# The last expert mixture of a four-stage network: all experts for every row, against rows sorted by their expert through DRAM

## The edit

The last stage is no longer `moe_phase` but a new function, `routed_phase`, written out without loops, in two passes with a plan between them.

Pass A, 16 steps, one for each sequence: load the rows, statistics, normalise (now on ScalarE), transposes, router, greatest logit and its sigmoid. VectorE marks each row's one expert (`choose`); five matmuls against a triangle and against ones (`orders`) count, for each row, the earlier rows of the same expert; `places` turns that into a row number in a DRAM table `region`, in which each expert has a stretch of its own. Four indirect DMAs from GpSimd (one for each 128 rows, one row number per partition) write the 512 rows there, each row of 260 numbers: 256 of x, then minus mean times scale, the scale (inverse deviation times sigmoid), the row's token number, and a zero. The experts' weights are loaded and split once, after steps 2 and 4.

`plan`: VectorE computes from the counts how many blocks of 512 rows each expert needs, and for each of NBLK = 16 + 8 - 1 = 23 blocks its expert and its first row. SyncE reads the eight end rows into registers and writes a blank block behind each expert's rows, so that the last block of an expert is filled up; blocks that are not needed read blank rows. Blank rows carry token numbers beyond the last row, which the final DMA leaves out.

Pass B, always 23 blocks: SyncE loads a block from `region` (the address from a register, four slots), ScalarE scales and shifts the rows (`scaled`), TensorE transposes, the rows are split, and one expert is computed: `gate_up` is 24 matmuls of 256 columns and `down` 12 of 256 columns; the rows are stationary and the weights are the moving operand, whose address comes from a register that TensorE loads for each block (`value_load`). Then silu, product, four transposes of the hidden rows, the split, `down`, the sum with x (`add_rows`), and four indirect DMAs from GpSimd that write the rows to their places in the output. `xT_ps`, `xT_hl`, `gu_ps`, `h_hl` and `y_ps` have one buffer each. The tables made on the host (`ffn1_layout`) hold token numbers, levels and the triangle. The core of the diff:

```diff
...
+REGION = NSEQ * SEQ + SEQ
+ROW = D + 4
+MEAN, SCALE, TOKEN = D, D + 1, D + 2
...
+def routed_phase(nc, name, src, dst, wgu_d, wd_d, gate_d, tables_d, blank_d, half_d, ident_d):
...
+    NBLK = NSEQ + E - 1
+    SLOTS = 4
...
+    region = nc.dram_tensor(f"{name}_region", [E * REGION + SEQ, ROW], F32, kind="Internal").ap()
+    blocks_v = lambda row: region[row].rearrange("(p t) w -> p t w", t=T)
...
+            load(0)
+            for to, fr in ((half, half_d), (ident, ident_d), (gate, gate_d), (tables, tables_d), (blank, blank_d.rearrange("p (t w) -> p t w", w=ROW))):
+                sp.dma_start(to[:], fr).then_inc(tables_in, 16)
+            load(1)
+            load(2)
+            load(3)
+            sp.dma_start(wgu_raw[:], wgu_d.rearrange("p e c i -> p (e c i)")).then_inc(weights_in, 16)
+            sp.dma_start(wd_raw[:], wd_d.rearrange("p e d -> p (e d)")).then_inc(weights_in, 16)
+            sp.wait_ge(tables_in, 16 * TABLES)
+            sp.dma_start(blocks_v(slice(E * REGION, E * REGION + SEQ)), blank[:]).then_inc(blanked, 16)
+            for it in range(SLOTS, NSEQ):
+                load(it)
+            sp.wait_ge(plan_ready, 1)
+            for e in range(E):
+                end = sp.value_load(end_i[0:1, e:e + 1], min_val=0, max_val=E * REGION - SEQ)
+                sp.dma_start(blocks_v(bass.ds(end, SEQ)), blank[:]).then_inc(blanked, 16)
+            sp.wait_ge(blanked, 16 * (E + 1))
+            for k in range(SLOTS):
+                sp.wait_ge(scattered[k], NSEQ // SLOTS * 16 * T)
+            for b in range(NBLK):
+                k = b % SLOTS
+                begin = sp.value_load(start_i[0:1, b:b + 1], min_val=0, max_val=E * REGION)
+                after(sp, result_ready, b - SLOTS + 1)
+                sp.dma_start(rows[:, k], blocks_v(bass.ds(begin, SEQ))).then_inc(row_loaded[k], 16)
+            for k in range(2):
+                sp.wait_ge(written[k], (NBLK + 1 - k) // 2 * 16 * T)
...
+            def inverse_deviations(it):
+                k = it % SLOTS
+                pool.wait_ge(var_ready, it + 1)
+                after(pool, row_ready, it - SLOTS + 1)
+                order.link(nc.gpsimd.tensor_tensor(var[:], mv[:, k, :, 1], eps[:], ALU.add))
+                nc.gpsimd.tensor_tensor(rstd[:, k], var[:], half[:], ALU.pow).then_inc(rstd_ready, 1)
+            def scatter(it):
+                k = it % SLOTS
+                pool.wait_ge(row_ready, it + 1)
+                for t in range(T):
+                    nc.gpsimd.indirect_dma_start(region, bass.IndirectOffsetOnAxis(ap=place_i[:, k, t:t + 1], axis=0), rows[:, k, t, :], None).then_inc(scattered[k], 16)
+            inverse_deviations(0)
+            for it in range(NSEQ):
+                if it + 1 < NSEQ:
+                    inverse_deviations(it + 1)
+                scatter(it)
+            for b in range(NBLK):
+                k = b % 2
+                pool.wait_ge(result_ready, b + 1)
+                for t in range(T):
+                    nc.gpsimd.indirect_dma_start(dst, bass.IndirectOffsetOnAxis(ap=token_i[:, k, t:t + 1], axis=0), result[:, k, t, :], None,
+                                                 bounds_check=NSEQ * SEQ - 1, oob_is_err=False).then_inc(written[k], 16)
...
+            normalise(0)
+            evacuate(0)
+            for it in range(NSEQ):
+                if it + 1 < NSEQ:
+                    normalise(it + 1)
+                    evacuate(it + 1)
+                sigmoid(it)
+                if it == 2:
+                    split_hi()
+            def scaled(b):
+                k = b % SLOTS
+                act.wait_ge(row_loaded[k], (b // SLOTS + 1) * 16)
+                after(act, bT_in_psum, b)
+                for t in range(T):
+                    last = nc.scalar.activation(xn[:, t], rows[:, k, t, 0:D], ACT.Identity, scale=rows[:, k, t, SCALE:SCALE + 1], bias=rows[:, k, t, MEAN:MEAN + 1])
+                last.then_inc(xs_ready, 1)
...
+            scaled(0)
+            b_hi(0)
+            scaled(1)
+            for b in range(NBLK):
+                silu(b)
+                if b + 1 < NBLK:
+                    b_hi(b + 1)
+                h_hi(b)
+                if b + 2 < NBLK:
+                    scaled(b + 2)
...
+            def choose(it):
+                dve.wait_ge(logits_ready, it + 1)
+                after(dve, sig_ready, it - 1)
+                after(dve, order_ready, it - 1)
+                spread = lambda a: a.unsqueeze(2).to_broadcast([P, T, E])
+                link(nc.vector.tensor_copy(score[:], logits))
+                nc.vector.tensor_reduce(top[:, it % 2], score[:], AX.X, ALU.max).then_inc(top_ready, 1)
+                dve.wait_ge(top_ready, it + 1)
+                link(nc.vector.tensor_tensor(equal[:], score[:], spread(top[:, it % 2]), ALU.is_equal))
+                link(nc.vector.tensor_tensor(equal[:], equal[:], descending.unsqueeze(1).to_broadcast([P, T, E]), ALU.mult))
+                link(nc.vector.tensor_reduce(best[:], equal[:], AX.X, ALU.max))
+                nc.vector.tensor_tensor(chosen[:, it % 2], equal[:], spread(best[:]), ALU.is_equal).then_inc(chosen_ready, 1)
+            def places(it):
+                k = it % SLOTS
+                dve.wait_ge(order_ready, it + 1)
+                after(dve, scattered[k], it // SLOTS * 16 * T)
+                link(nc.vector.tensor_tensor(place[:], order_ps[:, 0:T], base[:].unsqueeze(1).to_broadcast([P, T, E]), ALU.add))
+                nc.vector.tensor_tensor(base[:], base[:], order_ps[:, T], ALU.add).then_inc(order_read, 1)
+                dve.wait_ge(order_read, it + 1)
+                dve.wait_ge(chosen_ready, it + 1)
+                link(nc.vector.tensor_tensor(place[:], place[:], chosen[:, it % 2], ALU.mult))
+                link(nc.vector.tensor_reduce(place_f[:], place[:], AX.X, ALU.add))
+                nc.vector.tensor_copy(place_i[:, k], place_f[:])
+                dve.wait_ge(sig_ready, it + 1)
+                column = lambda c: rows[:, k, :, c]
+                nc.vector.tensor_copy(column(TOKEN), token[:, it * T:(it + 1) * T])
+                link(nc.vector.tensor_tensor(column(SCALE), rstd[:, k], rw[:, it % 2], ALU.mult))
+                nc.vector.scalar_tensor_tensor(column(MEAN), mv[:, k, :, 0], -1.0, column(SCALE), ALU.mult, ALU.mult).then_inc(row_ready, 1)
...
+            shift_of(0)
+            stats_of(1)
+            for it in range(NSEQ):
+                if it + 1 < NSEQ:
+                    shift_of(it + 1)
+                choose(it)
+                if it + 2 < NSEQ:
+                    stats_of(it + 2)
+                places(it)
+                if it == 4:
+                    dve.wait_ge(hi_split, 1)
+                    nc.vector.tensor_tensor(wgu[1][:].rearrange("p e c i -> p (e c i)"), wgu_raw[:], wgu[0][:].bitcast(F32).rearrange("p e c i -> p (e c i)"), ALU.subtract)
+                    nc.vector.tensor_tensor(wd[1][:].rearrange("p e d -> p (e d)"), wd_raw[:], wd[0][:].bitcast(F32).rearrange("p e d -> p (e d)"), ALU.subtract).then_inc(lo_split, 1)
+            plan()
...
+            def add_rows(b):
+                k = b % SLOTS
+                dve.wait_ge(y_ready, b + 1)
+                after(dve, written[b % 2], b // 2 * 16 * T)
+                nc.vector.tensor_copy(token_i[:, b % 2], rows[:, k, :, TOKEN])
+                nc.vector.tensor_tensor(result[:, b % 2], y_ps[:], rows[:, k, :, 0:D], ALU.add).then_inc(result_ready, 1)
+            b_lo(0)
+            for b in range(NBLK):
+                times_up(b)
+                if b + 1 < NBLK:
+                    b_lo(b + 1)
+                h_lo(b)
+                if b:
+                    add_rows(b - 1)
+            add_rows(NBLK - 1)
...
+            def orders(it):
+                pe.wait_ge(chosen_ready, it + 1)
+                after(pe, order_read, it)
+                mine = chosen[:, it % 2]
+                nc.tensor.matmul(order_ps[:, 0:T], tri, mine, start=True, stop=False, skip_group_check=True)
+                for t in range(T):
+                    last = nc.tensor.matmul(order_ps[:, t + 1:T + 1], ones[:], mine[:, t].unsqueeze(1).to_broadcast([P, T - t, E]), start=False, stop=(t == T - 1), skip_group_check=True)
+                last.then_inc(order_ready, 1)
...
+            x_transposes(0)
+            for it in range(NSEQ):
+                router(it)
+                if it + 1 < NSEQ:
+                    x_transposes(it + 1)
+                orders(it)
...
+            def gate_up(b, e):
+                pe.wait_ge(blo_ready, b + 1)
+                after(pe, h_ready, b)
+                for t in range(T):
+                    tok = slice(t * P, (t + 1) * P)
+                    for c in range(DC):
+                        last = three(nc, gu_ps[:, t], [h[:, c, tok] for h in xT_hl], [w[:, bass.ds(e, 1), c].rearrange("p a i -> p (a i)") for w in wgu], c == 0, c == DC - 1)
+                last.then_inc(gu_ready, 1)
...
+            def down(b, e):
```

(23 more changed lines are left out.)

253 lines of the change are left out of this document (252 added, 1 removed).

## The computation

```python
x = x + _L1_ffn_ref(_layernorm(x, axis=-1), gate_w, w_gate, w_up, w_down)

def _L1_ffn_ref(hidden_states, gate_w, w_gate, w_up, w_down):   # H 256, I 128, E 8
    x = hidden_states.reshape(-1, h)
    logits = x @ gate_w.T
    top_v = jnp.max(logits, axis=-1)
    sel = jnp.argmax(logits, axis=-1)
    rw = jax.nn.sigmoid(top_v)
    for e in range(n_exp):
        mask = (sel == e).astype(x.dtype)
        xs = x * (rw * mask)[:, None]
        g = xs @ w_gate[e].T
        u = xs @ w_up[e].T
        out = out + u * jax.nn.silu(g) @ w_down[e].T
    return out
```

## The kernel as it stood

| what | value |
|---|---|
| median of three runs | 5747.0 us |
| the profiled execution, from its first to its last instruction | 5779.0 us |
| TensorE matmul busy | 4926.3 us, 85% of the span |
| VectorE, ScalarE, GpSimd busy | 3223.7, 2557.4, 2141.5 us |
| last stage, from its first DMA issue (5010.66) to the end | 768.3 us |
| busy in 5010 to 5779: TensorE, VectorE, ScalarE, GpSimd | 648.4, 508.1, 250.1, 24.7 us |
| DMA share in 5010 to 5779 | 0.08 |

### One profiled run, no edit

The page is one execution under the profiler, slowest core; times in us unless marked ns, Lnnn a source line. Parts: engine busy times, 40 slices in busy tenths (PEclk is TensorE's granted clock), DMA queues, the critical chain, the costliest instruction groups (busy, mean ns, idle before and its releaser), DMA issues. The chain is left out here.

```text
span 5779.0 us, 157090 instructions
## 1 busy us (share of the span) xinstructions
PE 4926.3 (85%) x63424; PEld 3754.5 (65%) x63424; DVE 3223.7 (56%) x7747; ACT 2557.4 (44%) x5523; POOL 2141.5 (37%) x2216
## 2 busy tenths in 40 slices
PE   4888988988997788885889989888888889788888
PEld 3666766766776677775666565666666666577777
DVE  3666666666666677775443343444444433366666
ACT  3444444444443333332554454555555544433333
POOL 4665665666563000000444444444455433300000
PEclk8999999999999899998997696989999877799999
DMA  2122212222211100001000000000000000000000
GB/s 84 45 51 60 55 48 64 55 48 64 54 44 43 44 21 17 22 22 58 4 16 7 2 9 8 9 9 9 16 9 9 9 8 4 34 23 22 22 22 22
DMA packets 143286, 169.27 MB, mean 29 GB/s; under 512 B 24976, under 2 KB 107792, under 8 KB 141072
## 3 DMA queue, kind: packets, MB, share of 16 engines
q1 hardware_dynamic: 142608, 159.64, 10.1%
HBM read 58.88 MB, written 33.55 MB: 16 GB/s over the span
## 5 line engine op out<-in xcount | busy, mean ns | idle before, releaser
L1561 POOL TENSOR_TENSOR c_prob<-c_prob,c_inv 128x512 f32<-128x512 f32 (+1 forms) x512 | 483.1, 949 | 958.2 <-DVE c_inv L1814 942.5
L1644 ACT ACTIVATE c_prob<-c_s_ps,c_nmax 128x256 f32<-128x256 f32 (+1 forms) x1024 | 451.9, 450 | 394.7 <-DVE c_nmax L1809 392.8
L1809 DVE TENSOR_REDUCE c_nmax<-c_s_ps 128x2 f32<-128x512 f32 (+1 forms) x512 | 317.6, 620 | 531.0 <-PE c_s_ps L2011 528.5
L2023 PE MATMUL c_t_ps<-c_ident,c_prob 128*128 128x128 f32 x1792 | 356.9, 323 | 14.0 <-POOL c_prob L1561 12.7
L847 POOL TENSOR_TENSOR a_swap<-a_swap,a_sin 128x512 f32<-128x512 f32 x128 | 171.4, 1339 | 435.5 <-DMA a_swap<-a_raw 435.5
L1655 ACT COPY c_pT<-c_t_ps 128x512 f32<-128x512 f32 (+1 forms) x512 | 275.4, 538 | 85.1 <-PE c_ab_ps L2041 71.7
L2011 PE MATMUL c_s_ps<-c_k,c_q 64*128 64x256 f32 (+1 forms) x1024 | 280.4, 358 | 0.0
L2023 PEld LDWEIGHTS c_t_ps<-c_ident,c_prob 128*128 128x128 f32 x1792 | 218.8, 159 | 90.2 <-issue 32.3
L211 POOL TENSOR_TENSOR b_var<-b_mv,b_eps 128x4 f32<-128x4 f32 x16 | 8.5, 532 | 701.4 <-DVE b_mv L303 701.4
L71 PE MATMUL a_w_ps<-a_xT_hi,a_wqk_hi 128*128 128x512 f32 x512 | 237.4, 464 | 32.2 <-DVE a_tmp L988 28.1
L71 PE MATMUL b_y_ps<-b_wd_hi,b_h_hi 128*128 128x256 f32 x576 | 177.1, 308 | 97.5 <-DVE b_acc L405 47.0
(11 more groups left out here) (335 smaller groups left out, 15918.6 us busy)
## 6 DMA issues: line engine op xcount, KB each, us to landing
a_swap<-a_raw SPq DMA_DIRECT2D x1024, 64.0 KB, 2.0
a_x_ln<-x SPq DMA_DIRECT2D x128, 64.0 KB
a_acc<-x SPq DMA_DIRECT2D x64, 128.0 KB
after_attn<-a_acc SPq DMA_DIRECT2D x64, 128.0 KB, 2.3
b_x_in<-after_attn SPq DMA_DIRECT2D x16, 512.0 KB, 4.6
after_ffn<-b_acc SPq DMA_DIRECT2D x16, 512.0 KB, 3.2
c_x_in<-after_ffn SPq DMA_DIRECT2D x16, 512.0 KB, 4.9
after_attn<-c_res SPq DMA_DIRECT2D x16, 512.0 KB, 4.6
```

The costliest lines, as they stand in the source:

```text
L1561: nc.gpsimd.tensor_tensor(p, p, inv[:, n % 4].unsqueeze(2).to_broadcast([P, 2, KB])[:, :, keys_of(i)], ALU.mult).then_inc(norm_ready, 1)
L1644: last = nc.scalar.activation(prob[:, n % 4, h, keys_of(i)], s_ps[:, n % 2, h, keys_of(i)], ACT.Exp, bias=nmax[:, n % 4, h:h + 1], accum_o ...
L1809: nc.vector.tensor_reduce(nmax[:, n % 4], s_ps[:, n % 2, :, keys_of(i)], AX.X, ALU.max, negate=True).then_inc(max_ready, 1)
L2023: last = nc.tensor.transpose(t_ps[:, n % 2, h, b], prob[:, n % 4, h, b * P:(b + 1) * P], ident[:])
```

## On the chip

The edit saved 4.4% of the run time.

The changed kernel takes 5522.7 us (median of four runs, 5484.8 to 5547.5) where the kernel before takes 5759.2 in the same comparison (four runs, 5746.0 to 5782.1): the recorded ratio is 0.9556, 95% interval 0.9485 to 0.9628 (the quotient of the two medians, 0.9589, lies inside it). So it is faster by 236 us. The forecast was 286 us less, 5461 us. Runs more than 1.5% above the fastest of the same kernel are left out of the ratios and medians given from here on.

What follows compares the result with a forecast made beforehand. TensorE, computing eight experts per row, bounds the last stage, with waits on VectorE on top. Head 23, pass A 209, bridge 28.7 and pass B 221.5 make 482 for 768.3 us, 286 less: 5461 us, range 5370 to 5610.

Steps and rivals of the forecast that it cites:

- S: Price of one indirect DMA on GpSimd, with its dispatch: taken as 1.2 us, from the power's 1.01.
- rivals 3 and 4: GpSimd: 3, slower, at S = 2.8 total 5612 us, chance 0.20; 4, its queue is the stage, loses from S = 3.7, 0.06.
- Pass A, one step: Serial chain through GpSimd, VectorE, ScalarE and TensorE at the lower clock: 9.42 + 4S = 14.2 us.
- 7.3 us, lies beside the scatters: Pass A: VectorE's split of the weights, 6144 columns, is covered by the scatters; otherwise it costs 7.3 us once.
- Head and bridge: Stretch before pass A's repeated steps, 23 us, and stretch from pass A to pass B's first work, 28.7 us.
- Pass B, one block: Chain from one `gate_up` to the next: 9.0 us, plus 0.3 for registers, 9.3; 22 of them 204.6.
- The transposes: Pass B, TensorE's transposes of the next block's rows on the path: 0.87 us at full clock.
- rival 1: Pass B: clock stays low, TensorE's 4.1 us on the path become 8.0, 86 us more, total 5547; chance 0.15.
- Rival 2: Pass B: weight addresses from registers set TensorE's pace, 40 us more, total 5501; chance 0.07.
- Tail: After pass B's 22 distances: last `gate_up` 2.8 us plus 14.1 from silu through four scatters to landing 3.2.
- The distance to the median: Profiled execution, 5779.0 us, stands 32.0 above the median; keeping that distance gives 5747.0 - 286 = 5461.

Runs made afterwards that it cites:

- The filled pause: Changed kernel plus 16 unread matmuls of 256 columns in TensorE's pause behind pass B's hidden transposes; last stage 507.2 us against 518.0.
- one line on GpSimd: Changed kernel with the inverse deviation computed two steps ahead in pass A instead of one; last stage 430.1 us against 518.0, whole 5406.4.

## Review

### Why the prediction was right, and where its sum was off

**What bounds the stage.** Right. TensorE's eight experts per row were the cost, and with one expert in blocks the stage fell by 250 us.

**S.** Taken as 1.2, measured 1.27 in pass A and 1.285 in pass B, so rivals 3 and 4 fall. The row it was taken from, the power, was near by luck and by kind: both hold GpSimd for about 1 us. The page's rule, the Trainium skill, DMA: Bandwidth & Descriptors, section on the anatomy of one DMA from GpSimd, came to an estimate of 2.3 us for the whole transfer; the landing times of 2.4 and 2.5 agree with it, and GpSimd is free after half of that.

**Pass A, one step.** 14.2 forecast, 14.15 measured, and piece by piece: scatters 4.86 (4.8), add and power 1.36 (1.67), shift 0.20 (0.25), normalise 2.13 (1.70), transposes 1.76 until `orders` starts (1.94), `orders` 2.18 (2.26), `places` 1.66 (1.6). Normalise was too small by 0.43 and add and power too large by 0.31; they cancel nearly. The low clock is as forecast, though TensorE was busy for 96 of 190 us, not for a third or less.

**The split of the weights.** The step that failed here is "7.3 us, lies beside the scatters". It lies beside them, but two of the scatters lengthen beside it, by 4.77 together. The Trainium skill, SBUF — State Buffer, section "Who interferes with whom", says that a VectorE instruction with two SBUF inputs contends with a GpSimd instruction that reads SBUF. The trace agrees, if the indirect DMA's reading of its row numbers counts as that: 4.95 us beside a subtraction of 4.42 in which both inputs are in SBUF. That page adds, as inferred, that such a subtraction should leave the writing of descriptors alone; here an indirect DMA did lengthen beside one. That the shared reading is the cause was not tried apart. The last step of pass A made up for most of it, by luck: it is 7.0 us shorter than the others, where I had 4.

**Head and bridge.** 23.6 for 23, 27.7 for 28.7. `plan` takes 4.2 (4.3), eight register reads with their stores 10.6 (9.6): a read alone is 0.50 in the median where I had 0.8, but 0.15 of register operations and the rest of the issue come on top.

**Pass B, one block.** 9.3 forecast, 10.28 measured, over 22 blocks 21 us. Two terms failed. `scaled`: 256 columns at 0.39, extrapolated from copies out of PSUM, are 0.59 each and 2.08 for four with 0.05 of hand-over, 0.48 more than 1.65; without the multiplication they are still 0.50. The transposes: 0.87 taken at full clock, 1.13 with hand-over in the short case and 2.00 in the long one, and two in three are long. The mean of these is 0.83 more. Against that, hand-overs and registers were set 0.3 too high in sum. I had both levels in front of me and made the lower one a rival for all of TensorE's work on the path, 3.9 us a block. After the first two blocks it came for one piece of the path alone, the transposes behind the pause of 2.65 us that `scaled` leaves, and in two blocks of three (and for `down`, beside the path): between the forecast and rival 1. The filled pause shows that this pause decides it.

**Registers.** Right that they hide: the matmuls with a register in their address start 0.117 apart, as in the earlier trace rows, and TensorE's register read takes 0.30 in its idle time. Rival 2 falls.

**Tail.** 30.7 for 16.9. Three parts, read from the timeline: block 21's hidden transposes and `down` stand ahead of block 22's on TensorE, and the last `down` waits for the sum of block 21 out of the one `y_ps` (the last sum ends at 5467.30 instead of 5461.2: 6.1); the last twelve indirect DMAs queue up on GpSimd, back to back from 5459.11 to 5474.22 (2.1 more than four alone); and the end comes 8.8 us after GpSimd's last instruction, where I had a landing of 3.2 (5.6). The landing is not what was mis-sized: SyncE sees it 2.1 us after the last DMA's start. The term that the sum lacks is GpSimd's `DRAIN`, which ends 7.4 us later.

**The distance to the median.** I subtracted the stage's gain from the median of before. The stage gained 250 in the profile and the medians differ by 236; two medians of four runs each, with a scatter of 63 us in the changed kernel's, don't hold more than that. Of the 62 us between 5461 and the measured 5522.7, 36 are the stage's, 12 are the kernel before, whose median was 5759.2 this time and not 5747.0, and 14 are this difference.

### What to carry to other kernels

When a kernel goes from one full engine to a chain of hand-overs, write the chain down as the order of each engine's instructions, and look at once for what merely stands in it: here one line on GpSimd was worth 88 us, more than a third of what the whole change gained. Price short instructions by the distance between instructions of their own size, not by a line through larger ones, and price TensorE's short series behind every pause at both clocks. Behind each removed wait, work out the next one beforehand: `scaled` early gave 30 us with four slots, because the loads stood right behind it, and with eight slots `down` and its one `y_ps` stood there.

### What the runs showed of the hardware

- An indirect DMA of 128 rows holds GpSimd for 0.96 us and the next starts 1.27 us after it, with rows of 256 and of 1040 bytes; it lands after 2.1 and 2.4 us.
- It took 4.95 us where VectorE had begun a subtraction of 4.42 us with both operands in SBUF 0.37 us ahead of it.
- The execution goes on for 9.8 us after the start of the last indirect DMA, and for 5.1 after that of a plain one from GpSimd. The instructions at the end of the stage (all have line 2149; min/median/max ns, start), in the changed kernel and, in the third row, with plain output DMAs:

```profile
L2149 POOLq DRAIN  x1: 13307/13307/13307, 5469.5 to 5469.5; - x1
L2149 SPq COMPARE_BRANCH  x1: 41/41/41, 5475.4 to 5475.4; - x1
...
L2149 POOLq DRAIN  x1: 4857/4857/4857, 5468.5 to 5468.5; - x1
```

SyncE's wait for the landing is over at 5475.4. Then everything waits for GpSimd's `DRAIN`, which lasts 13.31 us and ends at 5482.8, 7.4 us later; with plain DMAs it lasts 4.86 and ends 1.5 us after the landing. With every indirect DMA issued twice it lasts 19.70 and ends 6.9 us after the last one's start. What GpSimd does in it, the traces don't show.
- TensorE's granted clock was 0.50 in all of pass A, and also with the inverse deviation ahead, where it was busy for 78 of 90 us (at that clock) with series of short matmuls and small pauses:

```profile
5010.00:5100.00 90.00, 78.18 (x365) 77.24 (x364) 49.69 (x257) 39.81 (x68) 59.70 (x65) 0.50 0.37 126
```

- The scatter between whole executions is in the third stage, whose code is the same in all of them. From its first load to the last stage's it took 2268.5 us in the changed kernel's profile and 2455.6 in the one without the scale, and over the same 2210 us of both the granted clock was 0.89 and 0.82:

```profile
2730.00:4940.00 2210.00, 1956.88 (x11618) 1341.02 (x11619) 943.25 (x2181) 1158.52 (x3283) 1003.93 (x1232) 0.89 0.03 8
```

```profile
2730.00:4940.00 2210.00, 1966.51 (x10806) 1346.24 (x10896) 874.95 (x2048) 1094.63 (x3072) 935.04 (x1152) 0.82 0.03 8
```

TensorE got through fewer matmuls in the same time in the second one. Why the clock differs between executions of the same code, no run here tells.
